# ScalarE issues the result stores of a mixture-of-experts stage, tiles without attention alternate between two sets of PSUM banks, and first-layer weights lie in 2 KB rows

## The chip, the cores and the metric

One core of a Trainium2 chip runs the whole program in one launch, in float32. The engines are named as the profile names them: PE (TensorE, PEld its weight loads), DVE (VectorE), ACT (ScalarE), POOL (GpSimd) and SP (SyncE, which here only issues DMAs). The metric is the device time of one execution in microseconds; the times before are the median of three runs.

## The reference

An image tensor of 4 x 256 x 64 x 64 passes two layers. Layer 0 is a deformable 3 x 3 convolution behind a group norm. Layer 1 takes the 16,384 pixels as tokens of 256 channels: windowed attention (window 64, 8 heads, shifted by 32), then a mixture of experts. Only the last part matters for the change:

```python
logits = tokens.astype(jnp.float32) @ router_w.astype(jnp.float32).T
probs = jax.nn.softmax(logits, axis=-1)
rw, re = jax.lax.top_k(probs, TOP_K)          # 2 of 8 experts
...
for e in range(E):
    h = jax.nn.gelu(tokens @ w1[e] + b1[e], approximate=False)
    y = h @ w2[e] + b2[e]
    out = out + combine[:, e:e + 1] * y
```

## The kernel before, in words

`conv_stage` (layer 0) comes first and is not touched. `token_stage` then works in steps of 512 tokens. `step(i, par)`, written once for each engine, holds in step i

- attention for chunk i, in steps 0 to 31 (`att`),
- the experts, in steps 9 to 40 (`exp`, with m = i - 9): nine tiles of 128 rows per step, 288 in all, 72 per image,
- the weighted sum of the two expert results of each token, in steps 18 to 49 (`com`, with c = i - 18).

So steps 32 to 40 run experts and sums without attention, and steps 41 to 49 sums alone. Each engine runs its own instructions in the order in which they are written, and waits on semaphores that the others count up.

An expert tile g passes the engines in `expert_slot(m, t, ...)`, nine slots per step, with lags. SP reads the tile's row and its expert from a table (two `value_load`, L1074 and L1075) and loads the tokens into one of six `xs` buffers (L1077) and that expert's first weights into one of six `w1` buffers (L1078), as soon as the tile six earlier has been multiplied (`hid_ready`). In slot g PE transposes the tokens into bank `pt`, and ACT copies them to `xs_t` (L1258). One slot later PE multiplies by the first weights into bank `ph` (L1809), and ACT writes the gelu to `hid_t` (L1266). Another slot later PE multiplies by the second weights into bank `py` (L1818), and DVE adds the bias into one of four ring slots `ys` (L1425). `pt`, `ph` and `py` are one PSUM bank each (`pt` and `ph` are the two of `pa`, so the trace names them `pa`), and PE waits in each for the reading of the tile before. The store of `ys` to `results` is SP's: eight slots behind the loads, after them in the same queue (L1084). DVE waits with tile g + 4 until the store of tile g has landed (`ys_out`).

The table of an image's tiles (`tile_table`) and the rows of its tokens (`places`) are made by DVE at the start of the next image. POOL then scatters the last tokens (L1152) and writes pads (L1192), and SP waits for both (L1102, L1103) before it loads the first tile of that image; this falls between steps 16 and 17, 24 and 25, and 32 and 33.

For the sums, DVE computes indices (`combine_index`, L1627 to L1637), POOL gathers two results for each of 4 x 128 tokens (L1223, eight gathers), SP loads what they are added to into `acc` (L1113, in slot 3), and DVE adds them in eight operations after slot 4 (L1750, L1755). PE transposes the sums in two halves around slot 6, ACT copies them to `final` (L1364) and SP stores them (L1093, L1094).

At step 41 `flush` lets the last tiles out: two slots on PE, ACT and DVE, eight on SP, where each waits for its `ys`.

Of the kernel before, what the change touches and what calls it, by code (L numbers as in the profile page):

```python
# [20 lines left out]
ALU = mybir.AluOpType  # L21
# [3 lines left out]
P = 128  # L25
# [708 lines left out]
def token_stage(nc, x, conv, d, out, keep):  # L734
# [14 lines left out]
    T_ALL = T_IMG * B  # L749
    AHEAD, RING = 6, 4  # L750
    assert T_IMG % AHEAD == 0 and T_IMG % RING == 0
    HID_LAG, OUT_LAG, STORE_LAG = 1, 2, 8
    SCATTER = 16 * TOP_K * SUBS
# [4 lines left out]
    out_v = out.rearrange("b (h p) y x -> b p h (y x)", p=P)  # L758
    w1_v = d["w_1"].rearrange("e (h p) n -> e p h n", p=P)
    BODY, REST = CHUNK - SHIFT, SHIFT  # L760
# [8 lines left out]
    with ExitStack() as ctx:  # L769
# [237 lines left out]
        def columns(i):  # L1007

            return i % IMG_CHUNKS * CHUNK + SHIFT, (i + 1) % IMG_CHUNKS * CHUNK

        def key_bank(j):

            return pa if 0 < j <= EXPERT_LAG else fa
# [11 lines left out]
        def _(sp):  # L1025
# [219 lines left out]
        def _(act):  # L1245
# [7 lines left out]
            def expert_slot(m, t, par, who):  # L1253
                g = tile(m, t, 0)
                if g is not None:
                    act.wait_ge(xs_turned, g + 1)
                    at_least(act, hid_ready, g - 1)
                    act.activation(xs_t[:, (par + t) % 2, :, :].rearrange("p h n -> p (h n)"), pt[:, 0:C],  # L1258
                                   ACT.Copy).then_inc(xs_kept, 1)
                g = tile(m, t, HID_LAG)  # L1260
                if g is not None:
                    act.wait_ge(hid_ready, g + 1)
                    at_least(act, y_ready, g - 1)
                    e = who(t, HID_LAG)
                    for f in range(HALVES):
                        last = act.activation(hid_t[:, (par + t + 1) % 2, f, :], ph[:, f * P:(f + 1) * P], ACT.Gelu,  # L1266
                                              bias=b1[:, e, f:f + 1])
                    last.then_inc(hid_kept, 1)

            def keep_x(j):  # L1270
# [143 lines left out]
        def _(dve):  # L1414
# [3 lines left out]
            def expert_slot(m, t, par, who):  # L1418
                g = tile(m, t, OUT_LAG)
                if g is not None:  # L1420
# [3 lines left out]
                    at_least(dve, ys_out[r], g // RING * 16)  # L1424
                    dve.tensor_tensor(ys[:, r, :], py[:, 0:C], b2[:, who(t, OUT_LAG), :], ALU.add)\  # L1425
                       .then_inc(y_kept, 1)
# [276 lines left out]
            def step(i, par):  # L1703
# [14 lines left out]
                def slot(t):  # L1718
                    if exp:
                        expert_slot(m, t, m % 2, who)  # L1720

                if routes:
                    take_logits(i - 1)
# [17 lines left out]
                if com and c == 0:  # L1741
                    combine_index(0)
                if com and c + 1 < STEPS:
                    combine_index(c + 1)
                if com:
                    dve.wait_ge(acc_in, (c + 1) * 16)
                    for u in range(SUBS + 1):
                        if u < SUBS:
                            dve.wait_ge(got_in[u], (c + 1) * 32)
                            dve.scalar_tensor_tensor(acc[:, u, :], got[:, 0, u, :], gate_hist[:, c, u:u + 1],  # L1750
                                                     acc[:, u, :], ALU.mult, ALU.add).then_inc(acc_half, 1)
                        if u > 0:
                            v = u - 1
                            dve.wait_ge(acc_half, c * SUBS + v + 1)
                            dve.scalar_tensor_tensor(acc[:, v, :], got[:, 1, v, :],  # L1755
                                                     gate_hist[:, c, SUBS + v:SUBS + v + 1],
                                                     acc[:, v, :], ALU.mult, ALU.add).then_inc(acc_done, 1)
                if routes and new_image:
# [31 lines left out]
        def _(pe):  # L1790
# [3 lines left out]
            def expert_slot(m, t, par, who):  # L1794
                g = tile(m, t, 0)
                if g is not None:
                    pe.wait_ge(xs_in[g % AHEAD], (g // AHEAD + 1) * 32)
                    at_least(pe, xs_kept, g)
                    for h in range(HALVES):
                        last = turn(pt[:, h * P:(h + 1) * P], xs[:, g % AHEAD, h * P:(h + 1) * P])  # L1800
                    last.then_inc(xs_turned, 1)
                g = tile(m, t, HID_LAG)
                if g is not None:
                    pe.wait_ge(xs_kept, g + 1)
                    at_least(pe, hid_kept, g)
                    r = g % AHEAD
                    for f in range(HALVES):
                        for h in range(HALVES):
                            last = pe.matmul(ph[:, f * P:(f + 1) * P], w1[:, r, h, f * P:(f + 1) * P],  # L1809
                                             xs_t[:, (par + t + 1) % 2, h, :], start=(h == 0), stop=(h == HALVES - 1))  # L1810
                    last.then_inc(hid_ready, 1)
                g = tile(m, t, OUT_LAG)
                if g is not None:
                    pe.wait_ge(hid_kept, g + 1)
                    at_least(pe, y_kept, g)
                    e = who(t, OUT_LAG)
                    for f in range(HALVES):
                        last = pe.matmul(py[:, 0:C], hid_t[:, (par + t) % 2, f, :], w2[:, f, e, :],  # L1818
                                         start=(f == 0), stop=(f == HALVES - 1))
# [317 lines left out]
def laid_out(inputs):  # L2137
# [3 lines left out]
    def a(name):  # L2141
# [40 lines left out]
```

## Time and profile before

| what | us |
|---|---|
| runs (3) | 3836.03, 3845.16, 3848.27; median 3845.16 |
| the profiled execution | 3837.12 |
| its span, first to last instruction | 3835.1 |
| PE busy | 3266.6 (85%) |
| DVE busy | 2920.1 (76%) |
| POOL busy | 1987.5 (52%) |
| ACT busy | 1731.9 (45%) |

Layer 0 takes the first 1800 us or so, attention alone (steps 0 to 8) lasts to 2191 us, attention with experts (steps 9 to 31) to 3437 us, step 32 to about 3483 us, and the expert tiles of the last image (steps 33 to 40) to 3731 us; the rest is sums alone. Issuing a DMA does not count as busy, so SP has no busy time at all: how full its queue is has to be read from when it issues, and from what it waits for.

### The profile page before, as it was taken

How to read it: one execution, taken by the hardware profiler on the slowest of the kernel's cores; microseconds unless marked ns; L12 is line 12 of the kernel's file. 1: busy time of each engine (PE TensorE's matmuls, PEld its weight loads, DVE VectorE, ACT ScalarE, POOL GpSimd, SP SyncE). 2: the span in 40 equal slices, each digit the busy share in tenths (PEclk: the TensorE clock that was granted, in tenths of full speed). 3: DMA queues.
4: the chain of work that ended last, by engine and by line, in shares of the span. 5: the costliest groups of instructions: out<-in, count | busy, mean ns of one | idle time of the engine just before them, and what ended most of it. 6: DMA issues, size and time to landing. Idle time of an engine off the chain costs nothing.

```text
span 3835.1 us, 70789 instructions
## 1 busy us (share of the span) xinstructions
PE 3266.6 (85%) x21394; PEld 2532.2 (66%) x21394; DVE 2920.1 (76%) x7338; ACT 1731.9 (45%) x3521; POOL 1987.5 (52%) x1974
## 2 busy tenths in 40 slices
PE   5899989998999888885888799998899899986771
PEld 2667667776777666663665577777677777775651
DVE  2988998999898999994778777776788778863223
ACT  2555545555555555552333244443444344442331
POOL 2666666666766676762354433334354445444226
PEclk9999999999999999997888799998999899998995
DMA  6999999999999999993121244444465465566875
GB/s 225 401 408 411 394 387 411 411 403 379 403 410 410 402 403 400 404 401 106 56 67 61 93 138 143 139 133 155 139 186 183 137 193 187 165 183 190 240 208 181
DMA packets 454653, 992.02 MB, mean 259 GB/s; under 512 B 76340, under 2 KB 253940, under 8 KB 453128
## 3 DMA queue, kind: packets, MB, share of 16 engines
q0 software_dynamic: 192000, 675.39, 45.5%
q1 hardware_dynamic: 262280, 312.11, 25.7%
q8 instruction: 179, 2.93, 0.3%
q14 instruction: 194, 1.59, 0.1%
HBM read 825.79 MB, written 161.52 MB: 257 GB/s over the span
## 4 chain that ended last, share of the span: by engine, by line
PE 22%; DVE 14%; issue 5%; ACT 4%; POOL 4%; SPq 3%; DMA 2%; ACTq 0%; DVEq 0%; POOLq 0%
PE pa L1809 4%; PE py L1818 4%; PE ga L1882 3%; DVE prob L1613 2%; PE ga L1929 2%; PE fa L1872 2%; PE pf L1943 2%; PE ga L1792 2%; DVE ln_stats L1536 2%; DVE prob L1606 1%; POOL got L1223 1%; POOL slots L1152 1%; DVE top L1605 1%; PE ga L1922 1%; DVE total L1611 1%
## 5 line engine op out<-in xcount | busy, mean ns | idle before, releaser
L351 POOL DMA_INDIRECT rows<-table,idx_all x1152 | 1101.1, 956 | 597.2 <-DVE mixed_sb L523 349.3
L684 PE MATMUL ps_conv<-sampled,weights 128*128 128x256 f32 x4608 | 1100.2, 382 | 0.0
L523 DVE SCALAR_TENSOR_TENSOR ps_acc<-rows,wts_all,ps_acc 128x256 f32<-128x256 f32 x2304 | 956.8, 484 | 137.3 <-ACT ps_acc L379 112.9
L684 PEld LDWEIGHTS ps_conv<-sampled,weights 128*128 128x128 f32 x4608 | 837.7, 192 | 91.5
L379 ACT ACTIVATE ps_acc<-rows,wts_all 128x256 f32<-128x256 f32 x1152 | 534.1, 476 | 614.0 <-DMA rows<-table,idx_all 444.2
L523 DVE SCALAR_TENSOR_TENSOR mixed_sb<-rows,wts_all,ps_acc 128x256 f32<-128x256 f32 x1152 | 499.5, 475 | 0.0
L671 PE MATMUL ps_turn<-ident,mixed_sb 128*128 128x128 f32 x2304 | 371.2, 284 | 148.7 <-DVE mixed_sb L523 144.5
L671 PEld LDWEIGHTS ps_turn<-ident,mixed_sb 128*128 128x128 f32 x2304 | 255.5, 142 | 339.0 <-DVE mixed_sb L523 290.8
L1164 POOL TENSOR_TENSOR ln_rs<-ln_var,c_power 128x4 f32<-128x4 f32 x64 | 66.5, 1041 | 652.6 <-DVE ln_var L1542 652.6
L1818 PE MATMUL py<-w,hid_t 128*128 x1152 | 326.2, 408 | 83.7 <-DVE ys L1425 53.6
L1223 POOL DMA_INDIRECT got<-results,cidx x256 | 258.0, 1008 | 268.9 <-DVE acc L1755 174.3
L386 ACT ACTIVATE sampled<-ps_turn 128x512 f32<-128x512 f32 x576 | 334.9, 581 | 129.2 <-PE ps_turn L671 128.4
L1809 PE MATMUL pa<-xs_t,w 128*128 128x128 f32 x2304 | 332.3, 291 | 37.8 <-ACT hid_t L1266 37.8
L1425 DVE TENSOR_TENSOR ys<-py,b 128x256 f32<-128x256 f32 x288 | 121.6, 422 | 317.3 <-PE py L1818 188.5
L1152 POOL DMA_INDIRECT slots<-ctok,scat_idx x256 | 257.8, 1007 | 177.6 <-DVE scat_idx L1461 109.1
L1809 PEld LDWEIGHTS pa<-xs_t,w 128*128 128x128 f32 x2304 | 304.1, 206 | 47.5 <-issue 47.5
L1818 PEld LDWEIGHTS py<-w,hid_t 128*128 128x128 f32 x1152 | 210.0, 203 | 117.6 <-issue 99.1
L1266 ACT ACTIVATE hid_t<-pa,b 128x128 f32<-128x128 f32 x576 | 180.3, 363 | 190.4 <-PE pa L1809 168.4
L1848 PE MATMUL fa<-nrm_t,wqk 128*128 128x512 f32 x440 | 199.8, 597 | 2.2 <-ACT qt L1284 1.5
L1258 ACT ACTIVATE xs_t<-pa 128x256 f32<-128x256 f32 x288 | 110.2, 383 | 166.4 <-PE pa L1792 165.7
L1882 PE MATMUL ga<-kdiag,qt 128*64 128x256 f32 x1024 | 157.1, 456 | 21.4 <-DVE prob L1606 21.4
L1296 ACT ACTIVATE prob<-prob 128x1024 f32<-128x1024 f32 x64 | 67.3, 1052 | 236.0 <-DVE prob L1606 236.0
(194 smaller groups left out, 4502.2 us busy)
## 6 DMA issues: line engine op xcount, KB each, us to landing
w<-in_w SPq DMA_DIRECT2D x288, 256.0 KB, 3.5
xs<-slots SPq DMA_DIRECT2D x288, 128.0 KB, 2.4
results<-ys SPq DMA_DIRECT2D x288, 128.0 KB
table<-tok SPq DMA_DIRECT2D x68, 512.0 KB, 8.7
rows<-table,idx_all POOLq DMA_INDIRECT x1152, 11.5
raw<-in_x SPq DMA_DIRECT2D x8, 2048.0 KB, 11.2
conv_raw<-conv_sb SPq DMA_DIRECT2D x32, 512.0 KB, 8.0
firsts<-first SPq DMA_DIRECT2D x32, 512.0 KB
```

What stands on the lines that cost most here:

```text
L351: pool.indirect_dma_start(rows[:, g % RING, :], None, tables[b], bass.IndirectOffsetOnAxis(idx_all[:, par, r, j, q, t:t + 1], 0))\
L379: act.activation(ps_acc[:, g % (2 * ACCS), :], rows[:, g % RING, 0:C], ACT.Copy, scale=wts_all[:, par, r, j, q, t, 0:1]).then_inc(scaled, 1)
L386: act.activation(sampled[:, pair % FILES, :, :].rearrange("p h n -> p (h n)"), ps_turn[:, pair % TURNS, :], ACT.Copy).then_inc(filed, 1)
L523: ins = dve.scalar_tensor_tensor(mixed_sb[:, g % (2 * MIX), :] if corner == CORNERS - 1 else ps_acc[:, g % (2 * ACCS), :], rows[:, g % RIN ...
L671: last = pe.matmul(ps_turn[:, pair % TURNS, at:at + P], mixed_sb[:, g % (2 * MIX), h * P:(h + 1) * P], ident[:, :], is_transpose=True, sta ...
L684: last = pe.matmul(ps_conv[:, s % 2, m, :], weights[:, t, h, m * P:(m + 1) * P], sampled[:, pair % FILES, h, :], start=(t == 0 and h == 0 ...
L1152: pool.indirect_dma_start(slots, bass.IndirectOffsetOnAxis(scat_idx[:, par, k, u:u + 1], 0), tok[:, par, u, :], None).then_inc(scattered[p ...
L1223: pool.indirect_dma_start(got[:, k, u, :], None, results[c // IMG_CHUNKS % KEPT], bass.IndirectOffsetOnAxis(cidx[:, c % 2, k * SUBS + u:k ...
L1809: last = pe.matmul(ph[:, f * P:(f + 1) * P], w1[:, r, h, f * P:(f + 1) * P], xs_t[:, (par + t + 1) % 2, h, :], start=(h == 0), stop=(h == ...
L1818: last = pe.matmul(py[:, 0:C], hid_t[:, (par + t) % 2, f, :], w2[:, f, e, :], start=(f == 0), stop=(f == HALVES - 1))
L1848: last = pe.matmul(bank[:, n, :], wqk[:, h, cols], nrm_t[:, h, :], start=(h == 0), stop=(h == HALVES - 1))
L1882: last = pe.matmul(ga[64 * side:64 * side + 64, u % 2, g * 256:g * 256 + 256], qt[:, g, cols], kdiag[:, g, :, cols], start=True, stop=True)
```

## The change

Four edits, in `token_stage` and in the layout of one weight.

- The store of `ys` leaves SP's `expert_slot` and goes to the end of ACT's, with `STORE_LAG` 3 in place of 8. ACT waits for `y_kept` of the tile three back and issues the DMA. SP's flush goes; ACT's has three slots.
- From tile 207 on (`ALONE`, the first of step 32) odd tiles use banks of `fa` and `ga`, which attention no longer needs, in place of `pt`, `ph` and `py`. PE then waits for the tile two back (`free`).
- In steps 32 to 40 DVE computes the indices between slots 1 and 2, sums the first half of the tokens ahead of slot 4 and the second half behind it.
- `w_1` is laid out on the host as (expert, partition, 512), so that each partition's first weights are one row of 2 KB in place of two of 1 KB.

```diff
-    HID_LAG, OUT_LAG, STORE_LAG = 1, 2, 8
+    ALONE = (STEPS - IMG_CHUNKS - 1) * T_STEP
+    HID_LAG, OUT_LAG, STORE_LAG = 1, 2, 3
...
-    w1_v = d["w_1"].rearrange("e (h p) n -> e p h n", p=P)
+    w1_v = d["w_1"].rearrange("e p (h n) -> e p h n", h=HALVES)
...
+        def banks(g):
+            if g < ALONE or g % 2 == 0:
+                return pt, ph, py
+            return fa[:, 0, :], fa[:, 1, :], ga[:, 0, :]
+
+        def free(g):
+            return g if g < ALONE else g - 1
...
# SP: expert_slot
-                g = tile(m, t, STORE_LAG)
-                if g is not None:
-                    image, row = g // T_IMG, g % T_IMG * P
-                    sp.wait_ge(y_kept, g + 1)
-                    r = g % RING
-                    sp.dma_start(results[image % KEPT][row:row + P, :], ys[:, r, :]).then_inc(ys_out[r], 16)
...
-            def flush():
-                for t in range(STORE_LAG):
-                    expert_slot(STEPS, t)
-
-            steps(step, flush)
+            steps(step)
...
# ACT: expert_slot (its reads go to banks(g)[0] and banks(g)[1]), and its flush
+                g = tile(m, t, STORE_LAG)
+                if g is not None:
+                    image, row = g // T_IMG, g % T_IMG * P
+                    act.wait_ge(y_kept, g + 1)
+                    r = g % RING
+                    act.dma_start(results[image % KEPT][row:row + P, :], ys[:, r, :]).then_inc(ys_out[r], 16)
...
-                for t in range(OUT_LAG):
+                for t in range(STORE_LAG):
...
# DVE: step (index_ahead is combine_index as before, sums(first, end) the eight operations in a piece)
+                if com and exp and not att:
+                    index_ahead()
                 slot(2)
...
+                if com and exp and not att:
+                    sums(0, SUBS // 2)
                 slot(4)
...
+                if com and (att or not exp):
+                    index_ahead()
+                    sums(0, SUBS)
+                elif com:
+                    sums(SUBS // 2, SUBS)
...
# PE: expert_slot (the same for hid_kept and y_kept, with banks(g)[1] and banks(g)[2])
-                    at_least(pe, xs_kept, g)
+                    at_least(pe, xs_kept, free(g))
...
# host
-        "w_1": a("L1_ffn_w1"),
+        "w_1": a("L1_ffn_w1").reshape(E, HALVES, P, C).transpose(0, 2, 1, 3).reshape(E, P, HALVES * C),
```

The order of SP's instructions at the end of step 40 and in step 41, before: the last tile's loads, the stores behind them, and the load and stores of the next sums.

```order
L1074 TENSOR_LOAD row_in
L1074 ISA x2
L1075 TENSOR_LOAD w_of
L1075 ISA x2
L1077 ISA [waits hid_ready]
L1077 DMA xs<-slots 128x256
L1078 ISA
L1078 DMA w<-in_w 128x2x256
L1084 DMA results<-ys 128x256 [waits y_kept] x9
L1113 DMA acc<-firsts 128x1024 [waits out_turned]
L1093 DMA out<-final 128x2x480 [waits out_kept]
L1094 DMA out<-final 128x2x32
```

And now:

```order
L1085 TENSOR_LOAD row_in
L1085 ISA x2
L1086 TENSOR_LOAD w_of
L1086 ISA x2
L1088 ISA [waits hid_ready]
L1088 DMA xs<-slots 128x256
L1089 ISA
L1089 DMA w<-in_w 128x512
L1118 DMA acc<-firsts 128x1024 [waits out_turned]
L1098 DMA out<-final 128x2x480 [waits out_kept]
L1099 DMA out<-final 128x2x32
```

No store stands between the loads of a tile and what follows them, and the weights' load names one row per partition.

The order on ACT in the same step, one tile before the change:

```order
L1258 ACTIVATE xs_t<-pa 128x256 [waits hid_ready,xs_turned]
L1266 REGISTER_ALU [waits y_ready,hid_ready]
L1266 REGISTER_ALU
L1266 ISA
L1266 ACTIVATE hid_t<-pa,b 128x128
L1266 ISA
L1266 ACTIVATE hid_t<-pa,b 128x128
```

And now:

```order
L1259 ACTIVATE xs_t<-pa 128x256 [waits hid_ready,xs_turned]
L1267 REGISTER_ALU [waits y_ready,hid_ready]
L1267 REGISTER_ALU
L1267 ISA
L1267 ACTIVATE hid_t<-fa,b 128x128
L1267 ISA
L1267 ACTIVATE hid_t<-fa,b 128x128
L1275 DMA results<-ys 128x256 [waits y_kept]
```

The store stands behind the two halves of the gelu, with a wait of its own for DVE; the gelu of the odd tile reads `fa`.

## Rows read from the trace of the kernel before

**Rows 1.** Table by stretch: us; busy us (count) of PE, PEld, DVE, ACT, POOL; PE clock, DMA share, GB/s.
```profile
0.00:1800.00 1800.00, 1582.91 (x8778) 1181.84 (x8778) 1542.97 (x3891) 939.86 (x1953) 1129.88 (x1182) 0.98 0.97 382
...
2191.00:3437.00 1246.00, 1138.32 (x8959) 930.91 (x8957) 954.00 (x2320) 565.64 (x1114) 523.24 (x480) 0.94 0.52 159
...
3483.00:3731.00 248.00, 186.90 (x1092) 157.55 (x1092) 62.46 (x171) 80.11 (x234) 68.95 (x71) 0.92 0.77 229
3731.00:3835.00 104.00, 19.99 (x72) 12.88 (x72) 37.34 (x105) 10.75 (x18) 62.29 (x64) 0.50 0.58 178
```

**Rows 2.** Waits of SP's queue, 3483 to 3714 us (the whole list): us, times, longest.
```profile
SPq L1084 <- DVE ys L1425: 1.3, 3, 0.5
```

**Rows 3.** Timeline of SP, 3582 to 3590 us: start, us, engine, line, operation, out<-in.
```profile
3583.45 0.39 SPq L1078 DMA_DIRECT2D w<-in_w  x1
3583.89 0.47 SPq L1084 DMA_DIRECT2D results<-ys  x1
3585.88 0.33 SPq L1077 DMA_DIRECT2D xs<-slots  x1
```

**Rows 4.** Line 1078 from 3483 to 3714 us: duration ns min/median/max, first and last start.
```profile
L1078 SPq DMA_DIRECT2D w<-in_w x72: 383/384/939, 3484.0 to 3713.0; - x72
...
DMA to landing us min/median/max: 2.8/3.8/6.1
```

**Rows 5.** Line 1084 (the store), 3483 to 3714 us: who waited for it, us and times.
```profile
  DVE ys L1425: 98.1, 27
```

**Rows 6.** Waits of PE, 3483 to 3732 us: the first three of five, none for a load.
```profile
PE py L1818 <- DVE ys L1425: 33.8, 19, 16.1
PE py L1818 <- ACT hid_t L1266: 13.7, 9, 2.3
PE pf L1792 <- DVE acc L1755: 10.3, 8, 1.3
```

**Rows 7.** Timeline of PE, 3584 to 3588 us: the turns of two tiles that follow each other.
```profile
3584.91 0.38 PE L1792 MATMUL pa<-ident,xs 128*128 128x128 f32 x2
...
3587.20 0.38 PE L1792 MATMUL pa<-ident,xs 128*128 128x128 f32 x2
```

**Rows 8.** Timeline of PE, 3716 to 3732 us: a turn of sums, the last turn of tokens.
```profile
3718.09 0.60 PE L1792 MATMUL pf<-ident,acc 128*128 128x128 f32 x4
...
3720.55 0.38 PE L1792 MATMUL pa<-ident,xs 128*128 128x128 f32 x2
```

**Rows 9.** Timeline of DVE, 3727 to 3738 us; in brackets the idle time before and its end.
```profile
3731.02 0.42 DVE L1425 TENSOR_TENSOR ys<-py,b 128x256 f32<-128x256 f32 x1 [2.81 <-PE py L1818]
...
3736.03 0.88 DVE L1750 SCALAR_TENSOR_TENSOR acc<-got,gate_hist,acc 128x256 f32<-128x256 f32 x2 [3.74 <-DMA acc<-firsts]
```

**Rows 10.** Timeline of SP, 3709 to 3736 us: the last stores, and the load of acc.
```profile
3713.43 18.36 SPq L1084 DMA_DIRECT2D results<-ys  x9
3731.83 0.43 SPq L1113 DMA_DIRECT2D acc<-firsts  x1
```

**Rows 11.** Timeline of PE, 3462 to 3492 us, and a wait of SP, 3437 to 3484 us.
```profile
3489.68 2.07 PE L1818 MATMUL py<-w,hid_t 128*128 x4 [16.06 <-DVE ys L1425]
...
SPq L1103 <- DMA slots<-c_zero,pad_idx: 10.1, 1, 10.1
```

**Rows 12.** Timeline of PE at the starts of the second and the third image.
```profile
2616.11 2.07 PE L1818 MATMUL py<-w,hid_t 128*128 x4 [2.17 <-issue]
...
3074.30 1.13 PE L1818 MATMUL py<-w,hid_t 128*128 x4 [2.10 <-issue]
```

**Rows 13.** Timeline of ACT in a step with attention, 3182 to 3192 us.
```profile
3185.02 0.62 ACT L1266 ACTIVATE hid_t<-pa,b 128x128 f32<-128x128 f32 x2 [0.75 <-issue]
3185.66 1.28 ACT L1305 ACT_TABLE_LOAD   x1
```

**Rows 14.** Timeline of DVE in the same step.
```profile
3188.16 1.22 DVE L1611 TENSOR_REDUCE total<-prob 128x16 f32<-128x1024 f32 x1 [1.99 <-ACT prob L1296]
```

**Rows 15.** DMA traffic from 3483 to 3714 us.
```profile
DMA packets 48463, 54.36 MB, mean 235 GB/s; under 512 B 6870, under 2 KB 45384, under 8 KB 48436
```

More of the change, by code:

```diff
@@ L1257, in expert_slot @@
                     at_least(act, hid_ready, g - 1)
-                    act.activation(xs_t[:, (par + t) % 2, :, :].rearrange("p h n -> p (h n)"), pt[:, 0:C],
+                    act.activation(xs_t[:, (par + t) % 2, :, :].rearrange("p h n -> p (h n)"), banks(g)[0][:, 0:C],
                                    ACT.Copy).then_inc(xs_kept, 1)
@@ L1265, in expert_slot @@
                     for f in range(HALVES):
-                        last = act.activation(hid_t[:, (par + t + 1) % 2, f, :], ph[:, f * P:(f + 1) * P], ACT.Gelu,
+                        last = act.activation(hid_t[:, (par + t + 1) % 2, f, :], banks(g)[1][:, f * P:(f + 1) * P], ACT.Gelu,
                                               bias=b1[:, e, f:f + 1])
                     last.then_inc(hid_kept, 1)
+                g = tile(m, t, STORE_LAG)
[4 more added lines that the diff above has]
+                    act.dma_start(results[image % KEPT][row:row + P, :], ys[:, r, :]).then_inc(ys_out[r], 16)
             def keep_x(j):
@@ L1424, in expert_slot @@
                     at_least(dve, ys_out[r], g // RING * 16)
-                    dve.tensor_tensor(ys[:, r, :], py[:, 0:C], b2[:, who(t, OUT_LAG), :], ALU.add)\
+                    dve.tensor_tensor(ys[:, r, :], banks(g)[2][:, 0:C], b2[:, who(t, OUT_LAG), :], ALU.add)\
                        .then_inc(y_kept, 1)
@@ L1720, in slot, with index_ahead, sums @@
                         expert_slot(m, t, m % 2, who)
+                def index_ahead():
+                    if c == 0:
+                        combine_index(0)
+                    if c + 1 < STEPS:
+                        combine_index(c + 1)
+                def sums(first, end):
+                    if first == 0:
+                        dve.wait_ge(acc_in, (c + 1) * 16)
+                    for u in range(first, end + 1):
+                        if u < end:
+                            dve.wait_ge(got_in[u], (c + 1) * 32)
+                            dve.scalar_tensor_tensor(acc[:, u, :], got[:, 0, u, :], gate_hist[:, c, u:u + 1],
+                                                     acc[:, u, :], ALU.mult, ALU.add).then_inc(acc_half, 1)
+                        if u > first:
+                            v = u - 1
+                            dve.wait_ge(acc_half, c * SUBS + v + 1)
+                            dve.scalar_tensor_tensor(acc[:, v, :], got[:, 1, v, :],
+                                                     gate_hist[:, c, SUBS + v:SUBS + v + 1],
+                                                     acc[:, v, :], ALU.mult, ALU.add).then_inc(acc_done, 1)
                 if routes:
@@ L1739, in step @@
                     route(i - 1)
+                if com and exp and not att:
+                    sums(0, SUBS // 2)
                 slot(4)
[L1741 to L1757, printed above, removed]
+                if com and (att or not exp):
[3 more added lines that the diff above has]
+                    sums(SUBS // 2, SUBS)
                 if routes and new_image:
@@ L1797, in expert_slot @@
                     pe.wait_ge(xs_in[g % AHEAD], (g // AHEAD + 1) * 32)
-                    at_least(pe, xs_kept, g)
+                    at_least(pe, xs_kept, free(g))
                     for h in range(HALVES):
-                        last = turn(pt[:, h * P:(h + 1) * P], xs[:, g % AHEAD, h * P:(h + 1) * P])
+                        last = turn(banks(g)[0][:, h * P:(h + 1) * P], xs[:, g % AHEAD, h * P:(h + 1) * P])
                     last.then_inc(xs_turned, 1)
@@ L1804, in expert_slot @@
                     pe.wait_ge(xs_kept, g + 1)
-                    at_least(pe, hid_kept, g)
+                    at_least(pe, hid_kept, free(g))
                     r = g % AHEAD
@@ L1808, in expert_slot @@
                         for h in range(HALVES):
-                            last = pe.matmul(ph[:, f * P:(f + 1) * P], w1[:, r, h, f * P:(f + 1) * P],
+                            last = pe.matmul(banks(g)[1][:, f * P:(f + 1) * P], w1[:, r, h, f * P:(f + 1) * P],
                                              xs_t[:, (par + t + 1) % 2, h, :], start=(h == 0), stop=(h == HALVES - 1))
@@ L1814, in expert_slot @@
                     pe.wait_ge(hid_kept, g + 1)
-                    at_least(pe, y_kept, g)
+                    at_least(pe, y_kept, free(g))
                     e = who(t, OUT_LAG)
                     for f in range(HALVES):
-                        last = pe.matmul(py[:, 0:C], hid_t[:, (par + t) % 2, f, :], w2[:, f, e, :],
+                        last = pe.matmul(banks(g)[2][:, 0:C], hid_t[:, (par + t) % 2, f, :], w2[:, f, e, :],
                                          start=(f == 0), stop=(f == HALVES - 1))
```

## Prediction

> **What bounds the kernel now.** I read first the table by stage [rows 1]. The last three of its rows matter here. From 2191 to 3437 us attention and experts run together, with PE busy 1138 of 1246 us: a change must not lengthen that path. From 3483 to 3731 us the 72 tiles of the last image run alone; PE is busy 187 of 248 us and ACT 80, so something else sets the pace. From 3731 on only sums are left, at PE's lower clock level (0.50 of full speed).
>
> Who sets the pace alone? The waits of SP's queue come next: between 3483 and 3714 us SP waits 1.3 us in all [rows 2]. A queue that never waits and still issues only one pair of loads every 3.2 us is itself the limit. Its timeline [rows 3] shows what one tile costs it: the load of the tokens, the load of the first weights, the store of a result eight tiles old, and then 1.5 us without a DMA, in which it reads the next tile's row and expert (two register loads, lines 1074 and 1075). The load of the weights is issued 72 times, first at 3484.0 and last at 3713.0 [rows 4]: 229.0 us for 71 intervals, 3.23 each.
>
> PE follows through the store. DVE may not write a ring slot of ys before the store of four tiles earlier has landed; the store is issued by that same queue, behind the loads of a tile eight further on. So DVE waits for stores 27 times, 98.1 us [rows 5], and PE then waits 33.8 us for DVE to free the one y bank [rows 6]. Undisturbed, PE takes 3587.20 - 3584.91 = 2.29 us for a tile [rows 7]; 71 of them and 16 transposes of sums (about 0.5 us each, the first row of [rows 8]) are about 171 us. Store, load and compute thus have room under 229 us.
>
> **The change, part by part.**
>
> *Stores leave SP.* Removed from each SP interval: one store of 0.47 us and the 0.05 us to the next instruction (3583.89 - 3583.45 - 0.39 in [rows 3]), 0.52 us. SP has no wait there that could swallow it, and PE at 2.42 us a tile (171/71) is faster than the 2.71 that remain. 71 x 0.52 = **-36.9 us**; the loads then span 192.1 us.
>
> Here a rule speaks against it. The store's issue is small beside its transfer: the loads of the same queue take a median of 3.8 us from issue to landing [rows 4], the issue 0.47. The Trainium skill (DMA: Bandwidth & Descriptors, section Issuing engines are not separate DMA queues) says that DMAs started from several engines run on the same 16 DMA engines, and that this saves only the sequencer's time to start them, usually small relative to the DMA. Read as "worth nothing", this term would be 0 and the sum 3826. The row decides: without a wait in the queue, its issue time is the pace.
>
> *The end of the expert tiles.* The last weights are issued at 3713.00, the last turn on PE starts at 3720.55 and the last ys ends at 3731.44 [rows 8, 9]. Relieved of the ring, PE stands directly behind the loads: turn at 3.9 us after issue (median landing) in place of 7.5, **-3.6**. From turn to ys PE's work is a turn, two hidden and three output products, 0.38 + 2 x 1.06 + 3 x 1.12 less their overlap, about 5.5, and an addition with its handoff, 0.6: 6.1 in place of 10.9, **-4.8**.
>
> *The first sum behind them.* SP now holds nine stores, the last of them after 3731.4, before the load of acc at 3731.83 [rows 10]; DVE waits 3.74 us for it [rows 9]. Without stores in front, that load goes out when the sums before have been turned, over 8 us earlier. **-3.7**; the rest of the tail, one gather per 1.25 us on POOL, is untouched.
>
> *The start of the last image.* PE stands still for 16.06 us at 3489.68 because the stores lie behind SP's waits for the scatter and then, 10.1 us, for the pads [rows 11]. The stores now pass, but the first load, at 3484, still waits for the pads. PE gets ahead only of the 3.6 us counted above; no second gain.
>
> *The two earlier image starts* (steps 16 and 24) show the same stuck stores, hidden more by attention: PE stands 2.17 and 2.10 us at the output product of the last slot [rows 12]. **-4.3**. Should the next wait take these over, 0.
>
> *Two sets of banks, sums in two pieces.* Alone, PE has to wait for ACT or DVE only where it is ahead of them; with SP at 2.71 us a tile it is not. They keep DVE's four-sum run (about 3.5 us) from stopping PE: cover for the first term, nothing of their own. In step 32, sums wait for gathers and places for the sums, as now: 0.
>
> *Stores on ACT.* No DMA is issued by ACT here, so its price is bounded: below by 0 (the sequencer issues while an ACTIVATE runs), above by SP's 0.52 us. 207 of the 288 lie in steps with attention. Most fall where ACT idles; the one of slot 0 falls between the gelu that ends at 3185.64 and a table load that starts at 3185.66 [rows 13], and behind that chain DVE waits 1.99 us for the exponentials [rows 14]. 23 steps x 0.52 = 12 at most. I take the part that sticks out beyond one 0.36 us gelu, 23 x 0.16 = **+3.7**. What ACT waits for, y of three tiles back, is written a slot earlier; behind ACT in the queue stand the evictions of the next slot, which PE needs only a slot later.
>
> *2 KB rows.* Nothing on PE waits for a load [rows 6], so shorter transfers gain nothing. A plain 128-row load issues in 0.33 us, this one in 0.38 [rows 3]: between 0 and 71 x 0.05 = -3.6; I take **-2**. Against that, 54.36 MB [rows 15] in 194 us instead of 231 raise 235 GB/s to 280 and the 0.77 share of the DMA engines [rows 1] to about 0.92: **+4** for longer landings, bounds 0 and the 18 of the second rival.
>
> **Sum.** -36.9 - 3.6 - 4.8 - 3.7 - 4.3 + 3.7 - 2 + 4 = -47.6, from the profiled execution's 3837.1 us (span 3835.1): 3789.5. The median of the runs shown is 8 us above that execution, so I put **3791 us**, and 3778 to 3803 for this case alone.
>
> **Rivals.**
> 1. *SP's reads shorten too and PE sets the pace:* 171 us in place of 192, so 21 less: **3770**. For it: SP's remaining time is little above PE's. Against: nothing shortens the 1.5 us of register loads.
> 2. *The DMA engines become the bound:* they are at 0.77 now. If they saturate at 0.85 in the mean, the stretch takes 231 x 0.77 / 0.85 = 210 us, 18 more than 192: **3809**. For it: nearly all packets are under 2 KB [rows 15]. Against: up to 1800 us they ran at 0.97 [rows 1].
> 3. *ACT's issue holds SP's:* should a store started on ACT keep SP from starting a load for its 0.47 us, the interval stays at 3.2 us and the first term is gone: 3791 + 37 = **3828**, the rest staying. No row shows two such queues together. The Trainium skill (Perfetto Trace Analysis, section DMA Instruction — HWDGE (DVE, Sync)) has the descriptor generator locked for exclusive use; by it the 0.47 us would be lost only where two issues meet.
> 4. *ACT's stores lie on the attention path (slower):* 207 stores at 0.52 us are 108 us, 104 beyond the 3.7 counted: **3895**. It decides from (46 + 3.7)/207 = 0.24 us a store on. For it: PE is 91% busy there, and every late eviction can count. Against: ACT is busy 566 of 1246 us [rows 1], and only slot 0 has work directly behind it.
>
> **Chances.** About 0.3%, or 11.5 us, is what a measurement of this kernel can tell from no change. Forecast 0.58, rival 1 0.10, rival 2 0.20, rival 3 0.08 (mostly "same"), rival 4 0.04 (slower). That gives faster 0.89, same 0.07, slower 0.04. The range from 3770 to 3818 holds forecast and rivals 1 and 2 with their bounds; rivals 3 and 4 are left out.
>
> **What would show it.** Right: SP issues the 72 weight loads in about 192 us; DVE has next to no wait for stores; the 16 us stop is a wait for the first load instead; the sum after the last ys starts within 1 us of its index. Wrong: SP still at 3.2 us a tile; a SP wait for hidden products (then PE or ACT paces); DMA share near 1 with landings over 6 us; longer waits of DVE for ACT's exponentials between 2191 and 3437 us.

## The result, and the profile after

The changed kernel takes 3778.41 us (median of four runs, 3775.41 to 3784.39), the kernel before 3841.12 in the four runs beside them: a ratio of 0.9841, interval 0.9827 to 0.9856. It is faster by 62.7 us. The forecast of 3791 us lies 50 below the same median (its sum had 47.6), and the measured time lies at the lower edge of the 3778 to 3803 given for this case. The profiled execution took 3776.75 us with a span of 3774.7, so 60.4 us of span are to be found in the two traces. Cut at the same points as the sum of the prediction, they lie here:

| stretch | before | after | difference | forecast |
|---|---|---|---|---|
| up to the first load of weights of the last image | 3484.0 | 3476.3 | -7.7 | -0.6 |
| first to last of these 72 loads | 229.0 | 186.6 | -42.4 | -34.9 |
| last load to last turn on PE | 7.5 | 4.2 | -3.3 | -3.6 |
| last turn to the end of the last ys | 10.9 | 7.7 | -3.2 | -4.8 |
| to the first sum behind it | 4.6 | 0.8 | -3.8 | -3.7 |
| to the end | 99.1 | 99.1 | 0 | 0 |

The table by stretch of the kernel after (us; busy us of PE, PEld, DVE, ACT, POOL; PE clock, DMA share, GB/s) answers to [rows 1], cut at its own times:

```profile
2191.00:3428.00 1237.00, 1131.42 (x8960) 926.52 (x8957) 956.72 (x2320) 567.56 (x1114) 523.96 (x479) 0.94 0.51 160
3476.00:3667.00 191.00, 162.85 (x1058) 140.10 (x1058) 60.82 (x166) 79.55 (x227) 66.64 (x70) 0.96 0.92 289
3667.00:3775.00 108.00, 25.31 (x102) 17.04 (x102) 38.59 (x108) 12.95 (x25) 63.03 (x65) 0.54 0.58 179
```

The last image went from 248 to 191 us, with the DMA engines at 0.92 of their time in place of 0.77. Line 1089, the load of the weights, from 3470 to 3670 us (duration min/median/max, first and last start), and SP's timeline, which answer to [rows 4] and [rows 3]:

```profile
L1089 SPq DMA_DIRECT2D w<-in_w x72: 332/333/1407, 3476.3 to 3662.9; - x72
...
who waited for it (us, times):
...
  PE pa L1812: 25.3, 13
...
  PE fa L1812: 13.4, 16
```

```profile
3570.94 0.33 SPq L1088 DMA_DIRECT2D xs<-slots  x1
3571.46 0.33 SPq L1089 DMA_DIRECT2D w<-in_w  x1
3573.44 0.33 SPq L1088 DMA_DIRECT2D xs<-slots  x1
```

A tile costs SP 2.63 us in the mean (186.6/71), without a store, and the list of SP's waits from 3476 to 3663 us is empty. So SP is still the limit, and now PE waits for loads, 29 times, where none did so before. DVE's waits in the same stretch, all of three groups, answer to [rows 5]: the store is gone from them.

```profile
DVE ys L1432 <- PE py L1838: 69.3, 28, 17.7
DVE ys L1432 <- PE ga L1838: 59.0, 31, 5.8
DVE ys L1432 <- issue: 5.8, 2, 3.0
```

Timelines at three places: PE restarts in the last image ([rows 11]: 16.06 us of idle time before, ended by DVE; now 14.49, ended by the load), and the last turn on PE, then DVE's last ys and first sum ([rows 8, 9]):

```profile
3478.88 0.69 PE L1812 MATMUL pa<-ident,xs 128*128 128x128 f32 x2 [14.49 <-DMA w<-in_w]
...
3667.09 0.44 PE L1812 MATMUL fa<-ident,xs 128*128 128x128 f32 x2
```

```profile
3674.37 0.42 DVE L1432 TENSOR_TENSOR ys<-ga,b 128x256 f32<-128x256 f32 x1 [1.06 <-PE ga L1838]
...
3675.56 0.88 DVE L1741 SCALAR_TENSOR_TENSOR acc<-got,gate_hist,acc 128x256 f32<-128x256 f32 x2
```

What ACT's store costs ACT, from its timeline in step 32:

```profile
3437.13 0.37 ACT L1267 ACTIVATE hid_t<-fa,b 128x128 f32<-128x128 f32 x1 [0.73 <-PE fa L1829]
3437.27 0.33 ACTq L1275 DMA_DIRECT2D results<-ys  x1
3437.40 0.36 ACT L1267 ACTIVATE hid_t<-fa,b 128x128 f32<-128x128 f32 x1
```

The store starts under the first half of the gelu and ends under the second. The two halves take 0.63 us together, against 0.62 in [rows 13] with no store between: the price on ACT is nothing. Nor does attention pay, by DVE's waits from 2191 to the end of step 31, after and (second fence) before:

```profile
DVE total L1618 <- ACT prob L1303: 60.4, 46, 2.0
```

```profile
DVE total L1611 <- ACT prob L1296: 60.3, 46, 2.3
...
DVE ys L1425 <- DMA results<-ys: 9.2, 2, 4.7
```

The second row of before is in no list of after: the waits for a store at the two earlier image starts. What hung on them shows at the start of the second image, first on PE, after and then before, and below that in the table by stretch (columns as above), after and then before:

```profile
2617.10 1.59 PE L1838 MATMUL py<-w,hid_t 128*128 x4
2618.53 1.85 PE L1963 MATMUL pf<-wr,tok_t 128*128 128x8 f32 x16
2620.31 2.00 PE L1902 MATMUL ga<-kdiag,qt 128*64 128x256 f32 x16
```

```profile
2617.97 3.42 PE L1943 MATMUL pf<-wr,tok_t 128*128 128x8 f32 x16
2621.32 3.74 PE L1882 MATMUL ga<-kdiag,qt 128*64 128x256 f32 x16
```

```profile
2618.50:2622.20 3.70, 3.70 (x33) 2.99 (x32) 1.50 (x4) 1.23 (x2) 2.39 (x2) 1.00 1.02 341
```

```profile
2616.00:2625.00 9.00, 8.89 (x37) 6.74 (x37) 1.72 (x5) 0.23 (x1) 5.08 (x5) 0.50 0.79 240
```

In before PE stops for 2.17 us [rows 12], and the logits and the first scores behind it run at a granted clock of 0.50, the lower of the two levels. The stop did not bring this level on: in both kernels the clock fell earlier, amid idle times of over 5 us of PE, and it stayed low from 2601.2 to 2625.1 us before and from 2604.6 to 2618.2 after. Without the stop PE works on, the clock is at 1.00 from 2618.5, and the two take 3.85 us in place of 7.16. So 2.17 us of stop stood for 2.17 + 3.31, some 5.5 us. At the start of the third image, in before, the clock was back at 1.00 from 3072.3 us and fell again from 3075.7 to 3082.5, behind the stop of 2.10 us; in after it stays at 1.00 from 3068.8.

### The profile page after: what moved, and what is told of

Read it like the earlier page. It is cut to its first block, busy times and chain, and to the rows that moved or that the text cites. A ratio compares the mean times of both kernels' runs of the same rounds, so it can differ in the third digit from the quotient of the medians.

```text
span 3774.7 us, 70789 instructions
## 1 busy us (share of the span) xinstructions
PE 3234.8 (86%) x21394; PEld 2510.7 (67%) x21394; DVE 2923.1 (77%) x7338; ACT 1735.9 (46%) x3521; POOL 1986.6 (53%) x1974
## 4 chain that ended last, share of the span: by engine, by line
PE 21%; DVE 14%; issue 5%; POOL 4%; SPq 4%; ACT 4%; DMA 2%; ACTq 1%; DVEq 0%; POOLq 0%
PE pa L1829 3%; PE py L1838 3%; PE ga L1902 3%; DVE prob L1620 2%; PE ga L1949 2%; PE fa L1892 2%; PE ga L1812 2%; PE pf L1963 2%; DVE ln_stats L1543 2%; DVE prob L1613 1%; POOL got L1224 1%; POOL slots L1153 1%; DVE top L1612 1%; PE ga L1942 1%; DVE total L1618 1%
## 5 line engine op out<-in xcount | busy, mean ns | idle before, releaser
L1829 PE MATMUL pa<-xs_t,w 128*128 128x128 f32 x1976 | 283.8, 290 | 31.8 <-ACT hid_t L1267 31.7
L1838 PE MATMUL py<-w,hid_t 128*128 x988 | 272.1, 400 | 17.6 <-DVE ys L1432 14.9
L1829 PEld LDWEIGHTS pa<-xs_t,w 128*128 128x128 f32 x1976 | 259.5, 205 | 39.0 <-issue 39.0
L1432 DVE TENSOR_TENSOR ys<-py,b 128x256 f32<-128x256 f32 x247 | 104.1, 421 | 181.9 <-PE py L1838 154.1
L1267 ACT ACTIVATE hid_t<-pa,b 128x128 f32<-128x128 f32 x494 | 155.1, 364 | 144.4 <-PE pa L1829 125.0
L1838 PEld LDWEIGHTS py<-w,hid_t 128*128 128x128 f32 x988 | 179.9, 203 | 36.3 <-issue 20.7
L650 PE MATMUL ps_off<-padded,woff 128*32 128x512 f32 x1152 | 149.0, 611 | 5.9 <-DVE padded L463 5.9
```

The source lines that it names most:

```text
L1829: last = pe.matmul(banks(g)[1][:, f * P:(f + 1) * P], w1[:, r, h, f * P:(f + 1) * P], xs_t[:, (par + t + 1) % 2, h, :], start=(h == 0), st ...
L1838: last = pe.matmul(banks(g)[2][:, 0:C], hid_t[:, (par + t) % 2, f, :], w2[:, f, e, :], start=(f == 0), stop=(f == HALVES - 1))
```

## The experiments

Ratios are to the kernel before on the same chip, with their intervals; "loads" is the time from the first to the last of the 72 weight loads of the last image in the trace. After itself: 0.9841, loads 186.6.

**1. The store alone.** Before, with the store moved to ACT as in the change, SP's flush gone, and nothing else.

```diff
-    HID_LAG, OUT_LAG, STORE_LAG = 1, 2, 8
+    HID_LAG, OUT_LAG, STORE_LAG = 1, 2, 3
...
+                    act.dma_start(results[image % KEPT][row:row + P, :], ys[:, r, :]).then_inc(ys_out[r], 16)
```

> The kernel before with the store alone moved to ACT, three tiles back; one bank of each kind, sums whole after slot 4, first weights in 1 KB rows. Theory (SP's issue pace is what the store cost): the 72 weight loads of the last image go out in 190 us (2.68 each, 0.05 more than the changed kernel's 2.63), the start of the last image comes 8 us earlier, the drain is 6 us shorter, the first sum behind it 4 us earlier: 50 to 57 us less than before. Rival (bank sets and pieces are a condition of the gain): DVE's four sums of a step, about 3.5 us without pause, stop PE by some 2 us in each of the 8 steps, so 35 to 42 us less at most, with PE waiting for DVE's ys for over 15 us in that stretch.

Measured: 3799.40 us, 0.9892 (0.9875 to 0.9909); loads 195.4. That is 43 us less than before, below the theory and at the upper edge of the rival. PE's waits from 3483 to 3686 us, three of five groups:

```profile
PE pf L1788 <- DVE acc L1751: 10.5, 8, 1.3
PE py L1814 <- DVE ys L1421: 9.1, 11, 1.4
PE py L1814 <- issue: 3.8, 7, 1.3
```

Eight waits of 1.3 us ahead of the sums and eleven for DVE's ys; none is for a load. For ys alone that is 9.1 us, less than the rival's 15. SP in turn waits 4.3 us for hidden products. And PE is late at the end: the last turn starts 10.9 us after its load (4.2 in after), the last ys ends 11.5 us after that (7.7).

**2. Everything but the store.** After, with the store back on SP, eight tiles behind, and SP's flush.

```diff
-    HID_LAG, OUT_LAG, STORE_LAG = 1, 2, 3
+    HID_LAG, OUT_LAG, STORE_LAG = 1, 2, 8
...
+                    sp.dma_start(results[image % KEPT][row:row + P, :], ys[:, r, :]).then_inc(ys_out[r], 16)
```

> The changed kernel with the store alone put back on SP, eight tiles back; two sets of banks, sums in pieces and 2 KB rows stay. Theory: the weight loads of the last image stay at 3.1 to 3.2 us each (3.6 us less in all through the 2 KB rows), DVE still waits some 100 us for stores: 0 to 6 us less than before. Rival (second banks let PE run ahead, so they give part of the gain by themselves): 15 us less or more, with DVE's wait for stores cut to half.

Measured: 3822.69 us, 0.9952 (0.9934 to 0.9970); loads 224.0. DVE's waits from 3482 to 3706 us, the first row of four, and SP's, the whole list:

```profile
DVE ys L1436 <- DMA results<-ys: 147.9, 58, 19.3
...
SPq L1095 <- DVE ys L1436: 4.0, 12, 0.6
```

The loads behaved as the theory says, 3.15 us each, though DVE waits 148 us for stores: that wait is not the pace. The theory missed the rest: the time is 18 us shorter, as much as the rival had, but without the rival's sign, since DVE's wait for stores grew instead of falling to half. The last turn follows its load by 4.3 us and the last ys follows by 8.2, against 7.5 and 10.9 before: 5.9 us that banks and pieces give without the store's move. The loads give 5.0 more, and the last image starts 2.3 us earlier. Experiments 1 and 2 take 42 and 18 us off (by their ratios, on 3842) and the change 61: the two halves nearly add up.

**3. A longer ring, twice.** Before, with eight ys buffers.

```diff
-    AHEAD, RING = 6, 4
+    AHEAD, RING = 6, 8
```

> The kernel before with eight ys buffers in place of four, the store still on SP and eight tiles back. Theory (SP's issue is the pace, the ring wait only passes it on): DVE's waits for stores go, but the weight loads stay at 3.2 us each; PE now waits for loads instead; 4 to 10 us less than before, from the last turn standing directly behind its load and from the stops of 2 us at the two earlier image starts. Rival (the four buffers are the bound, SP only follows PE): the loads fall below 2.8 us each and the time by 30 us or more.

Measured: 3819.91 us, 0.9938 (0.9920 to 0.9956), but the execution with a trace took 3832.59 and the other three 3815.75, 3815.88 and 3823.95. In the trace the loads take 230.9 us, 3.25 each; PE waits 39.4 us for loads and DVE no longer for stores; the last turn follows its load by 3.7 us, and the stop at the start of the second image is gone. In this trace all is as the theory has it: with the ring's wait gone, SP issues as slowly as before. The time is not: by the ratio it is 24 us below before, above the 4 to 10 expected, and of the four executions only the traced one, 10 us below, fits.

> The kernel before with eight ys buffers once more, for its trace: of four executions one, whose trace was kept, took 3833 us, the others 3816 to 3824. Theory (SP's instruction times differ between executions): should this one be at 3824 or below, the 72 weight loads go out in under 222 us in place of 230.9. Rival: the loads are at 230 us again and the difference lies in the steps with attention, whose first tile of the last image then starts 8 us earlier or more than 3486.6 us.

Measured: 3832.61 us, loads 231.1 us, first load of the last image 0.5 us earlier. The execution to be explained did not come again. The record of the three faster ones holds one hint: a mean granted clock of 0.939 to 0.940, against 0.935 in both traced ones. With two levels, 0.50 and 1.00, that is an estimated 460 us at the lower one in place of 500 (for 0.9395 of 3813 us and 0.935 of 3830), and 40 us less at half the clock are worth at most 20 us where PE is the limit. That would suffice for the 17 us; in which steps it fell, and whether SP's loads were any faster, no trace shows.

**4. Rows of 1 KB.** After, with the first weights laid out as before.

```diff
-        "w_1": a("L1_ffn_w1").reshape(E, HALVES, P, C).transpose(0, 2, 1, 3).reshape(E, P, HALVES * C),
+        "w_1": a("L1_ffn_w1"),
```

> The changed kernel with first weights in 1 KB rows again. Theory: the issue of a weight load goes from 0.33 to 0.38 us, the 71 intervals of the last image from 186.6 to about 190 us: 3 to 4 us more than the changed kernel, 59 less than before. Rival (half-size packets crowd the DMA engines now that they carry more in less time): landings over 5 us, PE waiting for loads, 10 us or more above the changed kernel. Second rival: nothing at all, the shorter issue only lengthens what follows it.

Measured: 3785.49 us, 0.9855 (0.9839 to 0.9872); loads 190.6. The interval overlaps that of after, so the time does not decide; the trace does: 4.0 us longer loads, of a median issue of 0.373 us in place of 0.333. The first theory holds.

**5, 6 and 9. Banks and pieces.** After with one bank of each kind; with whole sums; and with both.

```diff
         def banks(g):
-            if g < ALONE or g % 2 == 0:
-                return pt, ph, py
-            return fa[:, 0, :], fa[:, 1, :], ga[:, 0, :]
+            return pt, ph, py
...
-                if com and exp and not att:
-                    sums(0, SUBS // 2)
```

> The changed kernel with one bank of each kind for all tiles; sums in pieces, stores on ACT and 2 KB rows stay. The stores-only kernel ran 14 us above the changed kernel with 1 KB rows, so banks and pieces are worth 14 us together. Theory A (each removes a wait of PE of its own: 10.8 us in 12 waits for ys there, and 1.3 us ahead of each step's sums): 5 to 9 us above the changed kernel, near 3785. Theory B (the pieces alone are enough, since SP at 2.63 us a tile is slower than PE): 0 to 2 us above it. Theory C (each needs the other): 12 us or more above it.

> The changed kernel with indices and all eight sums behind slot 4 also in the steps without attention; two sets of banks, stores on ACT and 2 KB rows stay. Theory A: the 1.3 us that PE waits ahead of the sums of each step come back, 5 to 9 us above the changed kernel. Theory B (the second banks alone are enough): 0 to 2 us above it. Theory C: 12 us or more above it.

Measured: 3779.64 us, 0.9837 (0.9816 to 0.9858), loads 187.7; and 3777.99 us, 0.9832 (0.9810 to 0.9853), loads 186.8. Each alone changes nothing that these times can show: theory B in both. One thing does change in the trace with one bank: from the last turn to the end of the last ys it takes 11.3 us, against 7.7 in after.

> The changed kernel with both undone: one bank of each kind and whole sums; stores on ACT and 2 KB rows stay. One bank alone and whole sums alone each left the time where it was. Theory (either of them is enough to keep PE behind SP's loads, without both PE falls behind): 10 to 16 us above the changed kernel, near 3791, with PE waiting for ys and ahead of the sums by 20 us in all and the last turn 8 us or more behind its load. Rival (the 14 us between the stores-only kernel and the one with 1 KB rows came with the short rows): 0 to 4 us above the changed kernel.

Measured: 3800.44 us, 0.9891 (0.9855 to 0.9928); loads 195.8. With both undone it is 19 us slower than after by the ratios, 22 by the medians, a little over the theory. PE's waits from 3486 to 3690 us, three of five groups:

```profile
PE py L1830 <- DVE ys L1430: 11.2, 12, 1.6
PE pf L1804 <- DVE acc L1744: 10.3, 8, 1.3
PE py L1830 <- issue: 5.9, 10, 1.4
```

In the trace 9.2 us of it are loads (SP now waits for hidden products), 10.1 the last turn and the last ys, and 6.2 lie ahead of the last image, where the edit changes nothing. The 2 KB rows give nothing in this kernel (experiment 1 had 1 KB rows and ran as long): PE has become the bound.

**7. ACT's stores only in the steps without attention.** After, with the tiles below 207 stored by SP, eight tiles behind.

```diff
+                g = tile(m, t, SP_LAG)
+                if g is not None and g < ALONE:
...
-                if g is not None:
+                if g is not None and g >= ALONE:
```

> The changed kernel, but ACT issues the stores of the tiles from step 32 on alone; all earlier tiles are stored by SP, eight tiles back, as before. Theory (what the two earlier image starts gave is PE's stop behind SP's waits and the low clock after it): the stops of 2.1 us at the output product and the slow logits and scores (3.4 and 3.7 us in place of 1.9 and 2.0) are back at both starts, 5 to 10 us above the changed kernel, near 3786. Rival (ACT's stores cost attention something, which this gives back): at or below the changed kernel, 3768 to 3778.

Measured: 3791.99 us, 0.9874 (0.9853 to 0.9895): 13 us above after by the ratios. DVE's waits from 2191 to 3440 us, one row; PE's timeline and the table by stretch at the start of the second image:

```profile
DVE ys L1438 <- DMA results<-ys: 9.2, 2, 4.6
```

```profile
2621.89 1.12 PE L1844 MATMUL py<-w,hid_t 128*128 x4 [2.01 <-issue]
2622.86 3.06 PE L1969 MATMUL pf<-wr,tok_t 128*128 128x8 f32 x16
2625.84 3.74 PE L1908 MATMUL ga<-kdiag,qt 128*64 128x256 f32 x16
```

```profile
2621.90:2629.50 7.60, 7.60 (x36) 5.71 (x36) 1.58 (x5) 0.28 (x1) 5.08 (x5) 0.59 0.90 270
```

The two waits for stores are back, and behind them the stop and the low clock. From ACT's copy of the normed tokens (`nrm_t`) of a step to that of the next, step 16 takes 69.7 us (64.0 in after, 70.1 before) and step 24 75.2 (70.3, 75.8): 10.6 us in these two steps. What came back is what the theory names; in size the 13 us are a little above its 5 to 10.

**8. One register load in place of two.** After, with row and expert packed into one number.

```diff
-                    row = sp.value_load(row_in[0:1, g:g + 1], min_val=0, max_val=2 * BUFFER - P)
-                    e = sp.value_load(w1_of[0:1, g:g + 1], min_val=0, max_val=E - 1)
+                    both = sp.value_load(row_in[0:1, g:g + 1], min_val=0, max_val=(2 * BUFFER - P) * E + E - 1)
+                    row, e = upto(both >> 3, 2 * BUFFER - P), upto(both & (E - 1), E - 1)
...
-                dve.tensor_scalar(row_in[:, at], rows_f[:, 2, :], first_row, None, ALU.add)
-                dve.tensor_copy(w1_of[:, at], own)
+                chained(dve.tensor_scalar(rows_f[:, 2, :], rows_f[:, 2, :], first_row, float(E), ALU.add, ALU.mult))
+                dve.tensor_tensor(row_in[:, at], rows_f[:, 2, :], own, ALU.add)
```

> The changed kernel with a tile's row and expert packed into one number by DVE (row times 8 plus expert), so that SP reads one register per tile in place of two and takes it apart with a shift and a mask. Theory (SP's time without a wait is still the pace at 2.63 us a tile): 0.5 to 0.6 us less per tile until PE's own 2.3 to 2.5 sets the pace, loads of the last image in 165 to 178 us in place of 187, 8 to 18 us below the changed kernel, near 3765. Rival (the DMA engines or PE already set the pace): within 4 us of the changed kernel, with SP waiting for hidden products or the loads landing later.

Measured: 3747.11 us, 0.9751 (0.9729 to 0.9773), faster than both kernels. The load of the weights, and the table by stretch:

```profile
L1088 SPq DMA_DIRECT2D w<-in_w x72: 332/333/1511, 3476.9 to 3632.1; - x72
```

```profile
3476.00:3632.00 156.00, 145.17 (x1006) 131.64 (x1007) 57.64 (x159) 74.62 (x216) 60.95 (x63) 0.98 1.01 343
```

155.2 us, 2.19 a tile: 31.4 us less than after and beyond the 8 to 18 expected, since PE did not stop it at 2.3 to 2.5. SP's waits there are 0.2 us in all.

**11. The same in the kernel before.** Stores on SP, ring of four, one bank, whole sums; only the two register loads become one.

> The kernel before, with stores on SP, four ys buffers, one bank and whole sums, in which SP reads one packed number per tile in place of two. Theory (SP's instructions are the pace, whichever they are): 0.44 us less per tile as in the changed kernel, the weight loads in 198 us in place of 229, 28 to 36 us less than before, near 3810. Rival (the wait for the store in the ring of four is a bound of its own): less than 15 us below before, and SP still near 3.1 us a tile or waiting for hidden products.

Measured: 3814.16 us, 0.9929 (0.9905 to 0.9953); loads 198.6 us as the theory has it, 27 us less than before by the ratio, just under its 28 to 36. The traced execution, 3819.24, is one of the slower ones: its last image starts 9.3 us later than in before, which is not explained. SP's waits from 3493 to 3692 us, the whole list:

```profile
SPq L1076 <- PE pa L1808: 10.4, 14, 1.7
SPq L1083 <- DVE ys L1424: 6.4, 16, 0.9
```

Without touching the store, a shorter SP slot gives a gain of the same kind as moving it. The waits of the first row, for hidden products, are a sign that the rival had named: PE, with one bank and whole sums, has begun to hold SP up.

**12. One register load for two tiles.** After, with row (in units of 128) and expert of two tiles packed by DVE into one number, twelve bits each.

```diff
+                    if g % 2 == 0:
+                        pair.append(sp.value_load(row_in[0:1, g // 2:g // 2 + 1], min_val=0, max_val=2 ** 24 - 1))
+                    v = pair[-1] >> 12 if g % 2 else pair[-1]
```

> The changed kernel in which SP reads one packed number for two tiles. With one read per tile SP still never waited for PE: 2.19 us a tile, PE 2.25 with its sums. Theory (PE and the ring take over just below): SP waits for hidden products, the loads take 146 to 154 us, 32 to 40 us below the changed kernel, 0 to 8 below the kernel with one read per tile. Rival (SP is the pace still): 0.35 us less per tile, loads in 130 us, 50 us or more below the changed kernel. Second rival (the DMA engines are full): as with one read per tile, with landings over 5 us.

Measured: 3745.73 us, 0.9755 (0.9719 to 0.9790); loads 150.4. Within the measurement it is no faster than one read per tile. SP's waits from 3476 to 3627 us, the whole list, and two turns of PE:

```profile
SPq L1094 <- PE fa L1837: 8.7, 15, 1.2
SPq L1094 <- PE pa L1837: 3.5, 7, 0.7
```

```profile
3559.77 0.38 PE L1820 MATMUL pa<-ident,xs 128*128 128x128 f32 x2
...
3561.74 0.38 PE L1820 MATMUL fa<-ident,xs 128*128 128x128 f32 x2
```

SP waits for PE at last. PE's own time for a tile is 1.97 us with two sets of banks; 71 of them are 140 us, and the transposes of sums come on top. The second rival, full DMA engines, would make PE wait for loads; their share is 1.02 here, but PE's only wait for a load is the restart, 14.3 us, and it is busy for 145 of 151 us.

## Why the prediction was right, and where its steps were not

The sum was short by 12.8 of 60.4 us: 7.5 in the loads, 7.1 ahead of the last image, less 1.8 behind it. Its largest term had the right cause and nearly the right size; the other steps did not all hold.

- **SP's issue is the pace.** Shown: SP never waits in after; a ring of eight leaves the loads at 231 us (3); one register load less takes time off every tile in before and in after, 0.43 and 0.44 us (11, 8), though the two are so near in part by chance, as SP waits 10.4 us for PE in 11; and SP begins to wait for hidden products only where PE cannot follow (1, 9, 11, 12). The store was worth 71 x 0.54: 229.0 us down to 190.6 with 1 KB rows (4), -38.4 where -36.9 was forecast, and 224.0 down to 186.6 with 2 KB rows (2 and after), -37.4. In before's trace the store's issue and the gap behind it add up to 38.1 us over these 71 intervals; the forecast took one tile's 0.52, the mean is 0.54. By the reading of the Trainium skill (DMA: Bandwidth & Descriptors, section Issuing engines are not separate DMA queues) that such a move is usually worth little, the time would have stayed near 3826. The runs agree with its first half, as the stores' transfers stay on the same engines, and not with "small": what is saved is the sequencer's time, and here that was all that counted.
- **2 KB rows and crowding: both terms mis-sized.** The rows gave 4.0 us in the loads, not 2. The +4 for crowded DMA engines was not there: at 0.92 of their time none of PE's waits for loads is over 2.6 us but the restart, and at 1.01 and 343 GB/s (8) SP still paces. These 6 us and 1.5 of the store are what the loads took less than forecast.
- **Banks and pieces: named as cover, and rightly without a gain of their own in the loads, but the price of losing the cover was not worked out.** Either is enough for the loads, and both gone cost 19 us (5, 6, 9): at 2.6 us a tile PE with one bank and whole sums cannot keep up.
- **The end of the tiles: the sizes are near, the cause given was incomplete.** "Relieved of the ring, PE stands directly behind the loads" holds at the old pace (3). At the new one it needs banks or pieces: with the store alone moved, the last turn is 10.9 us behind its load (1), and with both, even with the stores on SP, it is 4.3 (2). From turn to ys the gain is that of the second banks, to which the prediction gave none: 11.3 us with one bank (5), 8.2 with two and the stores on SP (2). In after it is 7.7 us, not 6.1: the additions of matrix products leave out what PE waits there for ACT, such as 0.91 us for the last gelu.
- **The two earlier image starts: the step that failed in size.** Forecast -4.3 + 3.7 for ACT's stores; the traces show -6.1 and -5.5 in steps 16 and 24, and undoing it costs 10.6 there (7). The stop had been priced at its own length. The low clock that it prolonged or brought back was not counted, and ACT's stores cost nothing. With the shifts of the other steps it is -7.7 in place of -0.6.
- **The first sum and the restart** came as worked out, -3.8 for -3.7; 14.49 us of stop remain, ended by the load.
- **Rivals.** That SP's reads shorten too came true in small part: a tile's two register loads add up to 55.9 us over the 71 intervals before and to 51.4 after. That PE would then stop SP at 171 us is refuted as a price: the 2.29 us of [rows 7] were those of one bank of each kind, with two a tile takes 1.97 us, and the floor was 150 (12). That the DMA engines saturate at 0.85: 0.92 and then 1.01 were reached. (Its 3809 adds 18 us to a sum that already had 4 of them, and 171/71 is 2.41, not 2.42; neither changes the argument.) That ACT's issue holds SP's: SP's issues stay at 0.33 us while ACT's are at 0.326 to 0.378; the lock in the Trainium skill (Perfetto Trace Analysis, section DMA Instruction — HWDGE (DVE, Sync)) lengthened no issue here that the medians show. That ACT's stores lie on attention's path: 60.4 us of waits for its exponentials, as before, and taking these stores back made the kernel slower.

Open: the three faster executions of the ring of eight, of which only the granted clock is known; and shifts of some us in steps 9 to 16, which differ between kernels that are alike there (the 6.2 us in experiment 9), and the 9.3 us of experiment 11, which gather over steps 11 to 30. Differences of that size in the first row of the table are not assigned.

## What to carry to other kernels

When no wait appears in the queue that issues the loads and the engines behind it do wait, add up that queue's instructions per tile, register loads included: any of them that is moved or merged is worth its time, less what takes its place in the queue, until the next engine's own pace is reached, which is to be read where that engine has no handoff in its interval. Price a short stop of TensorE with the rows behind it, at the clock that they ran at. And test covers together: two edits that each look worthless alone may be replacing one another.

## What was not expected of the hardware

- The register load of the expert had a median of 0.476 us in before, where the queue issues a store per tile, and 0.271 us in after, where it does not; that of the row stays at 0.271 and 0.272. Why is not settled. The Trainium skill (DMA: Bandwidth & Descriptors, section Latency and other measured facts) puts the floor of such a load at about 600 ns; these rows go down to 0.26 us, and the measurement decides. With the two register instructions behind it and the gaps, a read takes 0.57 us of the queue (0.30 + 0.20 + 0.07, medians in after).
- A DMA issue of ScalarE runs under its own ACTIVATE: 0.33 us that moved nothing.
- At the start of the second image the stop of 2.17 us cost more in clock than in time: PE was still at 0.50 from 2616 to 2625 us, where without the stop it was at 1.00 from 2618.5. At the third, the clock was back at 1.00 and fell again behind a stop of 2.10 us.
